# Windowed attention in a three-layer kernel: scores computed with keys on the partitions, sums and normalisation by TensorE

## The chip, the cores and the metric

The kernel runs on the eight cores of one Trainium2 chip. Each core takes 2048 of the 16384 tokens, with 128 more on each side (T = 2304), and all cores run the same program on their own tokens; they exchange nothing. The metric is the device time in microseconds of the slowest core. TensorE (PE) multiplies, VectorE (DVE), ScalarE (ACT) and GpSimd (POOL) compute elementwise, SyncE (SP) and POOL issue the transfers.

## The reference

A residual stream x of shape (2, 8192, 1024) goes through half a mixture layer, an attention layer, and the mixture layer again:

```
x = x + 0.5 * ffn(layernorm(x))      # x_ + x_ @ W[argmax(x_ @ gate)], 8 experts of 1024x1024
x = x + attention(layernorm(x))
x = x + 0.5 * ffn(layernorm(x))
```

Attention has 16 heads of 64, rotary position embedding, and a window: query i sees keys i-128 to i+128.

```
scores = q @ k.T / 8 + bias          # bias: 0 within the window, -inf outside
attn   = softmax(scores, axis=-1)
out    = (attn @ v) @ Wout + bout
```

## The kernel before, in words

x stays in SBUF the whole time, features on the partitions (x_sb, 8 blocks of 128 features). Three phases follow each other with a barrier between them: mixture, attention, mixture. The change is in the attention phase alone.

Attention goes over four quarters of 512 queries (`for Q`), each with 768 keys. A quarter computes its layer norm statistics, v, q and k (bf16, q and k with features on the partitions, two heads in one block of 128), and then the loop of 32 slots at L849 (4 query tiles of 128 by 8 pairs of heads). After the loop the output projection runs on TensorE ("pss<-attnq_at,wbufB_at") and DVE adds it to x. The loop waits at its start for the last of k by DVE, and the projection waits at its start for all of ACT: nothing of the quarter before or after runs beside the loop, except weight transfers.

A slot is one query tile of one pair of heads: 128 queries by 384 keys, twice. Its work is a pipeline over the steps i of the loop. In one step the queues receive, in this order:

- ACT, slot i-2: the exponential of both heads from PSUM (pss) to fp32 (p32), 128x384 each, with the sum over the keys of each query as the accumulator (lr2), L857.
- TensorE, slot i: for each head a 384-column matmul that writes the window's bias through the identity, and a 384-column matmul of the query block (weights, 64 rows) with the keys, L873 to L882. It waits for the exponentials of slot i-2, whose PSUM it reuses.
- DVE, slot i-3: reciprocal of the sums, and two multiplications p32 to bf16 pn_bf, L887 to L900.
- TensorE, slot i-4: six transposes of pn_bf into PSUM (pspt), L908.
- ACT, slot i-5: copy of pspt to pt_sb, L919.
- TensorE, slot i-6: six value matmuls of 64 columns of weights and 128 columns of data into pso, L933; the heads take the two halves of the output partitions.
- ACT, slot i-7: cast of pso to attnq4, L951.

Every engine works its queue in order. A wait stands in the queue ahead of the instruction that needs it (`b.wait`, L77), and is left out where the engine has already waited for a later value of the same semaphore. Each buffer but pss has two copies (pr = j % 2); pss has two per head. The order is written out by hand, no scheduler moves anything.

Of the kernel before, what the change touches and what calls it, by code (L numbers as in the profile page):

```python
# [157 lines left out]
def build_program(cfg: CFG, phases=("ffn0", "attn", "ffn1")):  # L158
# [13 lines left out]
    biasq_d = nc.dram_tensor("biasq", [128, 3 * 384], F32, kind="ExternalInput").ap()  # L172
    out_d = nc.dram_tensor("outT", [D, cfg.own], F32, kind="ExternalOutput").ap()
# [20 lines left out]
    biasq_sb = sbuf("biasq_sb", [128, 3 * 384], BF16)  # L194
    ones_bf = sbuf("ones_bf", [128, 1], BF16)
# [14 lines left out]
    b.dma("pool", "dpl", biasq_sb[:], biasq_d[:])  # L210
    init_pl = b.count["dpl"]
# [364 lines left out]
    def emit_attn():  # L576
        with ExitStack() as ats:
# [54 lines left out]
            p32 = sb("p32", [128, 2 * 768], F32)  # L632
            pn_bf = sb("pn_bf", [128, 2 * 768], BF16)
            pt_sb = sb("pt_sb", [128, 2 * 768], BF16)
            nm2 = sb("nm2", [128, 4], F32)
            nm2s = sb("nm2s", [128, 4], F32)
            lr2 = sb("lr2", [128, 4], F32)
            rc2 = sb("rc2", [128, 4], F32)
# [92 lines left out]
            for Q in range(cfg.nq):  # L731
# [89 lines left out]
                with ExitStack() as pscope:  # L821
                    ps_s = pscope.enter_context(
                        nc.psum_tensor(f"pss{Q}", [128, 2048], F32))
                    ps_pt = [pscope.enter_context(
                        nc.psum_tensor(f"pspt{pp}{Q}", [128, 768], BF16))
# [8 lines left out]
                    Bcnt = [0] * n  # L834
                    Ccnt = [0] * n
                    Dcnt = [0] * n
                    Ecnt = [0] * n
                    Fcnt = [0] * n
                    Gcnt = [0] * n
                    Hcnt = [0] * n  # L840
                    Xd = [0] * n
# [7 lines left out]
                    for i in range(n + 8):  # L849
                        j = i - 2  # L850
                        if 0 <= j < n:
                            pr = j % 2
                            b.wait("act", "pe", Acnt[j])
                            if j >= 2:
                                b.wait("act", "dve", Dcnt[j - 2])
                            for jh in range(2):
                                Ccnt[j] = b.actv(  # L857
                                    p32[:, pr * 768 + jh * 384:
                                        pr * 768 + (jh + 1) * 384],
                                    ps_s[:, (2 * pr + jh) * 512:  # L860
                                         (2 * pr + jh) * 512 + 384],
                                    AF.Exp, bias=negc[:, 0:1],
                                    scale=0.125,
                                    accum=lr2[:, 2 * pr + jh:2 * pr + jh + 1])
                        if i < n:
                            qi, hp = slots[i]
                            bsel = bsel_of(i)
                            if i >= 2:
                                b.wait("pe", "act", Ccnt[i - 2])
                            for jh in range(2):  # L870
                                hb = jh * 64
                                sb2 = ((i % 2) * 2 + jh) * 512
                                b.mm(ps_s[:, sb2: sb2 + 384], idb[:],  # L873
                                     biasq_sb[:, bsel * 384:(bsel + 1) * 384],
                                     True, False)
                                Acnt[i] = b.mm(
                                    ps_s[:, sb2: sb2 + 384],
                                    q_sb[hb:hb + 64, hp * cfg.qown + qi * 128:
                                         hp * cfg.qown + (qi + 1) * 128],
                                    k_sb[hb:hb + 64, hp * R + qi * 128:  # L880
                                         hp * R + qi * 128 + 384],
                                    False, True)  # L882
                        j = i - 3
                        if 0 <= j < n:
                            pr = j % 2
                            b.wait("dve", "act", Ccnt[j])
                            c = b.recip(rc2[:, 2 * pr:2 * pr + 2],  # L887
                                        lr2[:, 2 * pr:2 * pr + 2])
                            b.wait("dve", "dve", c)
                            if j >= 2:  # L890
                                b.wait("dve", "pe", Ecnt[j - 2])
                            for jh in range(2):
                                Dcnt[j] = b.ts(
                                    "dve",
                                    pn_bf[:, pr * 768 + jh * 384:
                                          pr * 768 + (jh + 1) * 384],
                                    p32[:, pr * 768 + jh * 384:
                                        pr * 768 + (jh + 1) * 384],
                                    rc2[:, 2 * pr + jh:2 * pr + jh + 1],
                                    ALU.mult)  # L900
                        j = i - 4
                        if 0 <= j < n:
                            pr = j % 2
                            b.wait("pe", "dve", Dcnt[j])
                            if j >= 2:
                                b.wait("pe", "act", Fcnt[j - 2])
                            for kb in range(6):
                                Ecnt[j] = b.tr(  # L908
                                    ps_pt[pr][:, kb * 128:(kb + 1) * 128],
                                    pn_bf[:, pr * 768 + kb * 128:  # L910
                                          pr * 768 + (kb + 1) * 128],
                                    idb[:])
                        j = i - 5
                        if 0 <= j < n:
                            pr = j % 2
                            b.wait("act", "pe", Ecnt[j])
                            if j >= 2:
                                b.wait("act", "pe", Gcnt[j - 2])
                            Fcnt[j] = b.cp("act",  # L919
                                           pt_sb[:, pr * 768:(pr + 1) * 768],  # L920
                                           ps_pt[pr][:])
                        j = i - 6
                        if 0 <= j < n:
                            pr = j % 2
                            qi1, hp1 = slots[j]
                            b.wait("pe", "act", Fcnt[j])
                            if j >= 2:
                                b.wait("pe", "act", Hcnt[j - 2])
                            for jh in range(2):
                                h1 = hp1 * 2 + jh  # L930
                                hb1 = jh * 64
                                for kb in range(3):
                                    Gcnt[j] = b.mm(  # L933
                                        ps_o[pr][hb1:hb1 + 64, :],
                                        v_sb[:, (qi1 + kb) * 1024 + h1 * 64:
                                             (qi1 + kb) * 1024 +
                                             (h1 + 1) * 64],
                                        pt_sb[:, pr * 768 + jh * 384 +
                                              kb * 128:
                                              pr * 768 + jh * 384 +  # L940
                                              (kb + 1) * 128],
                                        kb == 0, kb == 2,
                                        tile_position=(0, hb1))
                        j = i - 7
                        if 0 <= j < n:
                            pr = j % 2
                            qi1, hp1 = slots[j]
                            b.wait("act", "pe", Gcnt[j])
                            if wout_pe:
                                b.wait("act", "pe", wout_pe)  # L950
                            Hcnt[j] = b.cp(  # L951
                                "act",
                                attnq4[:, hp1 * qtw + qi1 * 128:
                                       hp1 * qtw + (qi1 + 1) * 128],
                                ps_o[pr][:])
                    b.wait("pe", "act", b.count["act"])
                    wev = {0: 0, 1: 0}
# [95 lines left out]
def make_consts():  # L1053
# [5 lines left out]
    return ident, pswap  # L1059


def make_band_bias(left_edge, right_edge):
# [9 lines left out]
    out = np.ascontiguousarray(np.concatenate([band, first, last], axis=1))  # L1072
    for v in range(3):
        assert np.all(out[:, v * 384 + 128: v * 384 + 256] == 0.0)
# [67 lines left out]
```

How the kernel before makes its waits and increments, by code:

```python
    def emit(self, eng, fn, inc=None, n=1):  # L68
        if inc is None:
            self.ops[eng].append(fn)
            return 0
        self.count[inc] += n
        s = self.sems[inc]
        self.ops[eng].append(lambda E, fn=fn, s=s, n=n: fn(E).then_inc(s, n))
        return self.count[inc]
# [1 line left out]
    def wait(self, eng, sem, val=None):  # L77
        if val is None:
            val = self.count[sem]
        if val <= 0:
            return
        key = (eng, sem)
        if self.hw.get(key, 0) >= val:
            return
        self.hw[key] = val
        s = self.sems[sem]
        self.ops[eng].append(lambda E, s=s, v=val: E.wait_ge(s, v))
```

## Time and profile before

| | us |
|---|---|
| median of three runs (2577.45 to 2588.73) | 2582.03 |
| the profiled execution | 2580.0 |
| its span, slowest core (all cores 2564.3 to 2578.4) | 2578.4 |
| TensorE busy | 2050.0 |
| VectorE busy | 858.0 |
| ScalarE busy | 447.6 |
| GpSimd busy | 402.5 |

The profile is of one execution on the slowest core (core 6). The span runs from the first instruction to the last, and the remaining 1.6 us are around it. The two mixture phases take about 840 us each at the two ends, attention the time between. In the names, "pss<-k_sb_at,q_sb_at" is a matmul that reads k_sb and q_sb and writes pss, "128*128 128x384" its weights (rows*columns) and its output. Matmul records carry the instruction's whole duration, which overlaps the next one's; the spacing of their starts is what TensorE spends on each.

### The profile page before, as it was taken

Reading aid. Unit: us, or ns where it says so; the run is one execution under the profiler, and the core shown is the slowest. Engines: PE = TensorE matmul, PEld = TensorE weight load, DVE = VectorE, ACT = ScalarE, POOL = GpSimd, SP = SyncE. Lnnn points to the kernel's source line nnn. Section 1 sums busy time; section 2 is a strip of 40 time slices with the busy share of each in tenths; the row PEclk is TensorE's granted clock in tenths of the full one; section 3 lists DMA queues with packets and bytes.
Section 4 is the critical chain, followed back from the end, with each engine's and each line's share of the span. In section 5 each row is a group of like instructions: output and inputs, shape, how many; then the busy total and the mean of one; then the engine's idle time right before and its main releaser. Section 6 shows DMA issues by size and latency. Waiting matters only on the chain.

```text
span 2578.4 us, 27757 instructions; the slowest of 8 cores (2564.3 to 2578.4 us)
## 1 busy us (share of the span) xinstructions
PE 2050.0 (80%) x9754; PEld 1035.3 (40%) x9872; DVE 858.0 (33%) x1704; ACT 447.6 (17%) x1059; POOL 402.5 (16%) x511
## 2 busy tenths in 40 slices
PE   1695778989888389967977996898695989898972
PEld 0482223434446133423432442433482434343462
DVE  1203113232433444345234424523303233333232
ACT  1300000000000115512740461165300000000000
POOL 0000111514245200000000000000000115151543
PEclk9656989999999686578568657956656999999996
DMA  7003996445446652002001101201002554444565
GB/s 185 1 1 86 199 204 174 137 148 160 134 139 208 141 115 72 1 33 95 11 33 66 40 1 33 66 1 34 1 1 66 154 147 143 147 145 134 160 187 196
DMA packets 78117, 257.60 MB, mean 100 GB/s; under 512 B 9232, under 2 KB 20496, under 8 KB 73888
## 3 DMA queue, kind: packets, MB, share of 16 engines
q0 software_dynamic: 57648, 203.28, 28.9%
q1 hardware_dynamic: 20336, 52.55, 6.7%
q8 instruction: 83, 1.36, 0.2%
q14 instruction: 50, 0.41, 0.1%
HBM read 249.27 MB, written 33.63 MB: 110 GB/s over the span
## 4 chain that ended last, share of the span: by engine, by line
PE 72%; DMA 9%; DVE 9%; issue 3%; ACT 2%; POOL 2%; SPq 2%; DVEq 0%; POOLq 0%; ACTq 0%
PE pdf L93 35%; PE pss L93 11%; PE pq L93 5%; PE pgf L93 5%; PE pspt L98 4%; PE pv L93 3%; DMA webuff<-wexpT 3%; DMA webuff<-wexp_bf 3%; PE pbf L93 3%; PE pso L93 2%; SPq L150 2%; PE pba L93 1%; POOL uscrf L104 1%; DVE xc_at L104 1%; DVE qraw_at L104 1%
## 5 line engine op out<-in xcount | busy, mean ns | idle before, releaser
L93 PE MATMUL pdf<-lmbuff,webuff 128*128 128x512 bf16 (+1 forms) x5038 | 1041.7, 368 | 159.7 <-DVE lmbuff L104 85.2
L93 PEld LDWEIGHTS pdf<-lmbuff,webuff 128*128 128x128 bf16 x5120 | 509.8, 100 | 691.4 <-issue 216.5
L104 DVE TENSOR_TENSOR lmbuff<-xcf,mkbuff 128x1024 bf16<-128x1024 bf16 (+1 forms) x320 | 218.1, 691 | 683.3 <-PE pdf L93 665.3
L150 POOL DMA_DIRECT2D webuff<-wexp_bf x288 | 155.1, 539 | 990.3 <-PE pdf L93 820.8
L125 ACT CAST ev8f<-pdf 128x1024 bf16<-128x1024 f32 (+1 forms) x20 | 17.6, 930 | 1429.9 <-PE pdf L93 1429.9
L111 DVE TENSOR_SCALAR pn_bf_at<-p_at,rc_at 128x384 bf16<-128x384 f32 x256 | 96.1, 418 | 239.7 <-PE pspt L98 238.2
L141 ACT ACTIVATE p_at<-pss,negc_at 128x384 f32<-128x384 f32 x256 | 148.1, 591 | 36.0 <-PE pss L93 35.5
L93 PE MATMUL pss<-biasq_sb,idb 128*128 128x384 bf16 x256 | 128.3, 501 | 19.8 <-DVE k_sb_at L104 19.8
L93 PE MATMUL pss<-k_sb_at,q_sb_at 64*128 64x384 bf16 x256 | 127.6, 498 | 0.0
L93 PE MATMUL pgf<-gwT_sb,x_sb 128*128 128x8 f32 x576 | 123.2, 361 | 0.0
L93 PEld LDWEIGHTS pgf<-gwT_sb,x_sb 128*128 128x128 f32 x576 | 123.0, 333 | 0.0
L125 ACT COPY pt_sb_at<-pspt 128x768 bf16<-128x768 bf16 x128 | 102.7, 802 | 97.9 <-PE pso L93 89.8
L93 PE MATMUL pq<-xc_at,wbufA_at 128*128 128x256 bf16 (+1 forms) x512 | 99.8, 349 | 23.8 <-DVE q_sb_at L104 23.4
L98 PE MATMUL pspt<-idb,pn_bf_at 128*128 128x128 bf16 x768 | 105.1, 310 | 2.7 <-ACT pt_sb_at L125 2.7
L125 ACT CAST qraw_at<-pq 128x512 bf16<-128x512 f32 x96 | 49.5, 515 | 329.2 <-PE pq L93 292.6
L93 PE MATMUL pv<-wbufA_at,xc_at 128*128 128x512 bf16 x376 | 89.8, 402 | 19.6 <-DVE x_sb L104 15.9
L93 PE MATMUL p1f<-xb_g,ones_bf 128*1 128x512 bf16 (+1 forms) x80 | 35.5, 447 | 71.8 <-ACT xq_g L141 56.3
L141 ACT ACTIVATE xq_g<-x_sb 128x512 bf16<-128x512 f32 (+1 forms) x144 | 70.7, 550 | 118.7 <-DVE outq_at L111 51.2
L98 PEld LDWEIGHTS pspt<-idb,pn_bf_at 128*128 128x128 bf16 x768 | 71.6, 138 | 42.5 <-issue 42.5
L93 PEld LDWEIGHTS pq<-xc_at,wbufA_at 128*128 128x128 bf16 x512 | 52.6, 103 | 64.1 <-issue 33.8
L150 POOL DMA_DIRECT2D webuff<-wexpT x32 | 22.6, 709 | 357.0 <-PE pdf L93 306.4
L128 DVE CAST xb_g<-x_sb 128x512 bf16<-128x512 f32 (+1 forms) x144 | 49.0, 376 | 69.3 <-DMA gwT_sb<-gwT 48.7
(120 smaller groups left out, 1568.2 us busy)
## 6 DMA issues: line engine op xcount, KB each, us to landing
webuff<-wexp_bf POOLq DMA_DIRECT2D x288, 512.0 KB, 4.6
webuff<-wexpT POOLq DMA_DIRECT2D x32, 512.0 KB, 11.9
wexp_bf<-webuff SPq DMA_DIRECT2D x32, 512.0 KB, 9.1
wbufA_at<-wqkv_bf POOLq DMA_DIRECT2D x6, 2048.0 KB, 10.1
wbufB_at<-wqkv_bf POOLq DMA_DIRECT2D x6, 2048.0 KB, 9.9
x_sb<-xT SPq DMA_DIRECT2D x8, 1152.0 KB
mkbuff<-onehot_sc SPq DMA_DIRECT2D x64, 128.0 KB, 7.6
outT<-x_sb SPq DMA_DIRECT2D x8, 1024.0 KB, 12.1
```

What stands on the lines that cost most here:

```text
L93: E.matmul(a, b, c, start=st, stop=sp, tile_position=tp),
L98: "pe", lambda E, a=ps, b=in_, c=ident: E.transpose(a, b, c),
L104: eng, lambda E, o=out, x=a0, y=a1, op=op: E.tensor_tensor(o, x, y, op),
L111: lambda E, o=out, x=a0, s=s1, op=op: E.tensor_scalar(o, x, s, None, op),
L125: "act", lambda E, o=out, i=in_: E.copy(o, i), inc="act")
L128: eng, lambda E, o=out, i=in_: E.tensor_copy(o, i), inc=inc)
L141: E.activation(o, i, f, bias=b, scale=s, accum_out=a),
L150: eng, lambda E, o=out, i=in_: E.dma_start(o, i), inc=sem, n=16)
```

## The change

The scores are computed transposed, with the keys on the partitions, so that the exponentials can be used by the value matmuls without a transpose:

- For each head and each of the three key blocks of 128, a matmul has the key block as weights (64 rows, 128 columns) and the 128 queries as data. The bias is transposed on the host, and it is written through the identity for blocks 0 and 2 alone, since the middle block is all zeros.
- The exponentials go straight to bf16 pn_bf, which has four copies (s4 = j % 4), without an accumulator. The copy, the scaling and the transposes go.
- The sums over the keys are now over partitions: six matmuls with a column of ones as weights, three accumulated per head, into one row of 256 values in PSUM (ps_t).
- DVE copies that row to SBUF (srow) and takes the reciprocal in place.
- Two fp32 matmuls with one row of weights (hmask, ones for the 64 output partitions of one head) spread the reciprocals over the partitions into ps_t[:, 0:128].
- DVE copies this to tbuf and multiplies it with the value product: attnq4 = pso * tbuf. ACT's cast goes.
- The loop has 7 steps behind its last slot, before it had 8. At its end TensorE waits for DVE too. One more input, hmask (1x256 fp32), is loaded at the start of the program.

```diff
-                    for i in range(n + 8):
+                    for i in range(n + 7):
                         j = i - 2
                         if 0 <= j < n:
                             pr = j % 2
+                            s4 = j % 4
                             b.wait("act", "pe", Acnt[j])
-                            if j >= 2:
-                                b.wait("act", "dve", Dcnt[j - 2])
+                            if j >= 4:
+                                b.wait("act", "pe", Gcnt[j - 4])
                             for jh in range(2):
-                                    p32[...], ps_s[...], AF.Exp, bias=negc[:, 0:1], scale=0.125,
-                                    accum=lr2[:, 2 * pr + jh:2 * pr + jh + 1])
+                                    pn_bf[s4 ...], ps_s[...], AF.Exp, bias=negc[:, 0:1], scale=0.125)
...
-                                b.mm(ps_s[:, sb2: sb2 + 384], idb[:], biasq_sb[384 columns], True, False)
-                                Acnt[i] = b.mm(ps_s[:, sb2: sb2 + 384], q_sb[...], k_sb[384 columns], False, True)
+                                for kb in (0, 2):
+                                    b.mm(ps_s[128 columns of kb], idb[:], biasq_sb[block bsel * 3 + kb],
+                                         kb == 0, False)
+                                for kb in range(3):
+                                    Acnt[i] = b.mm(ps_s[128 columns of kb], k_sb[hb:hb + 64, block kb],
+                                                   q_sb[hb:hb + 64, 128 columns], False, kb == 2)
                         j = i - 3
-                            b.wait("dve", "act", Ccnt[j])      # reciprocal, two scalings
+                            b.wait("pe", "act", Ccnt[j])
                             if j >= 2:
-                                b.wait("dve", "pe", Ecnt[j - 2])
+                                b.wait("pe", "dve", Ecnt[j - 2])
+                            if j >= 4:
+                                b.wait("pe", "dve", Fp[j - 4])
+                            # six: ps_t[pr][0:1, 128 + jh * 128 ...] += ones_bf[:].T @ pn_bf[s4, jh, kb]
...
                         j = i - 4
-                            # six transposes of pn_bf, waits for Dcnt[j] and Fcnt[j - 2]
+                            b.wait("dve", "pe", Scnt[j])
+                            if j >= 2:
+                                b.wait("dve", "pe", Tcnt[j - 2])
+                            c = b.cp("dve", srow[pr], ps_t[pr][0:1, 128:384])
+                            Ecnt[j] = b.recip(srow[pr], srow[pr])
                         j = i - 5
-                            # ACT copy of ps_pt to pt_sb
+                            b.wait("pe", "dve", Ecnt[j])
+                            if j >= 2:
+                                b.wait("pe", "dve", Fp[j - 2])
+                            for jh in range(2):
+                                Tcnt[j] = b.mm(ps_t[pr][:, 0:128], hmask_sb[0:1, 128 of jh],
+                                               srow[0:1, 128 of pr, jh], jh == 0, jh == 1)
-                        j = i - 6
                             if j >= 2:
-                                b.wait("pe", "act", Hcnt[j - 2])
+                                b.wait("pe", "dve", Hcnt[j - 2])
                             # six value matmuls, Gcnt[j], now reading pn_bf[s4] in place of pt_sb[pr]
-                        j = i - 7
+                        j = i - 6
-                            Hcnt[j] = b.cp("act", attnq4[...], ps_o[pr][:])
+                            Fp[j] = b.cp("dve", tbuf[pr], ps_t[pr][:, 0:128])
+                            Hcnt[j] = b.tt("dve", attnq4[...], ps_o[pr][:], tbuf[pr], ALU.mult)
```

The operands are shortened here; their names and blocks are those of the code.

TensorE, in the middle of the loop, before: pss are the scores, pspt the transposes, pso the value product.

```order
L98 MATMUL pspt<-idb,pn_bf_at 128x128 x5
L93 MATMUL pso<-pt_sb_at,v_sb_at 64x128 x6
L93 MATMUL pss<-biasq_sb,idb 128x384 [waits act]
L93 MATMUL pss<-k_sb_at,q_sb_at 128x384
L93 MATMUL pss<-biasq_sb,idb 128x384
L93 MATMUL pss<-k_sb_at,q_sb_at 128x384
L98 MATMUL pspt<-idb,pn_bf_at 128x128 [waits dve]
```

TensorE at the same place of the changed program: pst holds the sums (1x128) and the spread reciprocals (128x128).

```order
L93 MATMUL pso<-pn_bf_at,v_sb_at 64x128 x5
L93 MATMUL pss<-biasq_sb,idb 128x128 [waits act]
L93 MATMUL pss<-biasq_sb,idb 128x128
L93 MATMUL pss<-q_sb_at,k_sb_at 128x128 x3
L93 MATMUL pss<-biasq_sb,idb 128x128 x2
L93 MATMUL pss<-q_sb_at,k_sb_at 128x128 x3
L93 MATMUL pst<-pn_bf_at,ones_bf 1x128 [waits dve]
L93 MATMUL pst<-pn_bf_at,ones_bf 1x128 x5
L93 MATMUL pst<-srow_at,hmask_sb 128x128 x2
L93 MATMUL pso<-pn_bf_at,v_sb_at 64x128 [waits dve]
```

In both, the first bias matmul of a step waits for ACT and stands directly behind the value matmuls of the step before. Where six transposes stood, six one-row sums and two broadcasts stand.

ACT, in the middle of the loop, before:

```order
L141 ACTIVATE p_at,lr_at<-pss,negc_at 128x384 [waits dve]
L141 ACTIVATE p_at,lr_at<-pss,negc_at 128x384
L125 COPY pt_sb_at<-pspt 128x768 [waits pe]
L125 CAST attnq_at<-pso 128x128
L141 ACTIVATE p_at,lr_at<-pss,negc_at 128x384 [waits dve]
```

ACT at the same place of the changed program:

```order
L141 ACTIVATE pn_bf_at<-pss,negc_at 128x384
L141 ACTIVATE pn_bf_at<-pss,negc_at 128x384 [waits pe]
L141 ACTIVATE pn_bf_at<-pss,negc_at 128x384
L141 ACTIVATE pn_bf_at<-pss,negc_at 128x384 [waits pe]
L141 ACTIVATE pn_bf_at<-pss,negc_at 128x384
```

The wait for DVE's scaling has become a wait for TensorE: it is the one for the value matmuls of the slot four earlier (Gcnt[j - 4]), and copy and cast are gone from ACT.

## Rows read from the trace of the kernel before

**Rows 1.** Page: TensorE's busy time; its granted clock in slices, tenths.

```profile
PE 2050.0 (80%) x9754; PEld 1035.3 (40%) x9872; DVE 858.0 (33%) x1704; ACT 447.6 (17%) x1059; POOL 402.5 (16%) x511
...
PEclk9656989999999686578568657956656999999996
```

**Rows 2.** Stretches, busy us: loop 1, loop 4, projection (PEclk is 0.50, 0.50, 1.00).

```profile
985.00:1082.00 97.00, 94.63 (x512) 40.77 (x514) 26.68 (x96) 67.79 (x192) 1.63 (x3) 0.50 0.09 27
...
1678.00:1774.00 96.00, 94.15 (x511) 40.43 (x511) 26.75 (x96) 67.77 (x192) 0.00 (x0) 0.50 0.00 1
1202.00:1207.00 5.00, 5.00 (x32) 2.90 (x30) 4.23 (x11) 1.83 (x4) 0.00 (x0) 1.00 0.01 3
```

**Rows 3.** Timeline (start, duration us), TensorE: first loop's begin and end.

```profile
985.13 0.48 PE L93 MATMUL pss<-biasq_sb,idb 128*128 128x384 bf16 x1 [5.22 <-DVE k_sb_at L104]
...
1082.15 0.63 PE L93 MATMUL pss<-attnq_at,wbufB_at 128*128 128x512 bf16 x1 [0.95 <-ACT attnq_at L125]
```

**Rows 4.** Groups, first loop: busy us, mean ns | idle, what ended it.

```profile
L98 PE MATMUL pspt<-idb,pn_bf_at 128*128 128x128 bf16 x192 | 26.3, 310 | 0.7 <-ACT pt_sb_at L125 0.7
...
L111 DVE TENSOR_SCALAR pn_bf_at<-p_at,rc_at 128x384 bf16<-128x384 f32 x64 | 24.0, 417 | 60.0 <-PE pspt L98 59.6 <-DVE rc_at L146 0.2
```

**Rows 5.** Timeline, first loop, one slot: TensorE and ACT.

```profile
1022.20 0.59 ACT L141 ACTIVATE p_at<-pss,negc_at 128x384 f32<-128x384 f32 x1
1022.26 0.82 PE L98 MATMUL pspt<-idb,pn_bf_at 128*128 128x128 bf16 x6
1022.66 0.22 ACT L141 ACTIVATION_READ_ACCUMULATOR p_at<-pss,negc_at 128x1 f32 x1
1023.01 0.54 PE L93 MATMUL pso<-pt_sb_at,v_sb_at 128*64 128x128 bf16 x6
...
1023.48 0.50 PE L93 MATMUL pss<-biasq_sb,idb 128*128 128x384 bf16 x1
...
1023.92 0.50 PE L93 MATMUL pss<-k_sb_at,q_sb_at 64*128 64x384 bf16 x1
...
1024.35 0.50 PE L93 MATMUL pss<-biasq_sb,idb 128*128 128x384 bf16 x1
...
1025.21 0.82 PE L98 MATMUL pspt<-idb,pn_bf_at 128*128 128x128 bf16 x6
```

**Rows 6.** Layer norm's one-column sums and copy: least/median/most ns.

```profile
L93 PEld LDWEIGHTS p1a<-xb_g,ones_bf x64: 79/79/128, 869.3 to 1568.6; 128*1 128x1 bf16 x64
...
L128 DVE COPY ameanr_at<-p1a x8: 411/544/680, 874.8 to 1569.5; 1x512 f32<-1x512 f32 x4, 1x256 f32<-1x256 f32 x4
```

**Rows 7.** Timeline, TensorE: fp32 matmuls with one row of weights.

```profile
886.05 2.68 PE L93 MATMUL pba<-ones,arstdr_at 1*128 1x1 f32 x12 [7.17 <-ACT arstdr_at L141]
...
889.16 1.19 PE L93 MATMUL pba<-arstdr_at,ones 1*128 1x512 f32 x1 [0.42 <-DVE rcolq_at L128]
890.14 1.05 PE L93 MATMUL pba<-arstdr_at,ones 1*128 1x512 f32 x1
...
892.93 0.76 PE L93 MATMUL pba<-arstdr_at,ones 1*128 1x256 f32 x1 [1.73 <-DVE srep_at L104]
893.48 0.63 PE L93 MATMUL pba<-arstdr_at,ones 1*128 1x256 f32 x1
```

**Rows 8.** Timeline, end of first loop: ACT and TensorE handing over.

```profile
1075.92 0.82 ACT L125 COPY pt_sb_at<-pspt 128x768 bf16<-128x768 bf16 x1
...
1076.85 0.56 PEld L98 LDWEIGHTS pspt<-idb,pn_bf_at 128*128 128x128 bf16 x6 [0.89 <-issue]
...
1077.61 0.54 PE L93 MATMUL pso<-pt_sb_at,v_sb_at 128*64 128x128 bf16 x6
...
1078.33 0.80 ACT L125 COPY pt_sb_at<-pspt 128x768 bf16<-128x768 bf16 x1 [0.56 <-PE pso L93]
```

**Rows 9.** Timeline, DVE: a 128x128 operation that reads PSUM.

```profile
1085.76 0.34 DVE L111 TENSOR_SCALAR outq_at<-pss,bout_sb 128x128 f32<-128x128 f32 x1
```

**Rows 10.** Timeline, TensorE: 256-column matmuls of the projection.

```profile
1201.74 0.82 PE L93 MATMUL pq<-xc_at,wbufA_at 128*128 128x256 bf16 x6
```

More of the change, by code:

```diff
@@ L885, in emit_attn @@
                             pr = j % 2
[L886 to L889 removed]
+                            s4 = j % 4
+                            b.wait("pe", "act", Ccnt[j])
                             if j >= 2:
[L891 removed]
+                                b.wait("pe", "dve", Ecnt[j - 2])
+                            if j >= 4:
+                                b.wait("pe", "dve", Fp[j - 4])
                             for jh in range(2):
[L893 to L900, printed above, removed]
+                                for kb in range(3):
+                                    Scnt[j] = b.mm(
+                                        ps_t[pr][0:1, 128 + jh * 128:
+                                                 128 + (jh + 1) * 128],
+                                        ones_bf[:],
+                                        pn_bf[:, s4 * 768 + jh * 384 +
+                                              kb * 128:
+                                              s4 * 768 + jh * 384 +
+                                              (kb + 1) * 128],
+                                        kb == 0, kb == 2)
                         j = i - 4
@@ L903, in emit_attn @@
                             pr = j % 2
-                            b.wait("pe", "dve", Dcnt[j])
+                            b.wait("dve", "pe", Scnt[j])
                             if j >= 2:
[L906 to L912, printed above, removed]
+                                b.wait("dve", "pe", Tcnt[j - 2])
+                            c = b.cp("dve",
+                                     srow[0:1, pr * 256: pr * 256 + 256],
+                                     ps_t[pr][0:1, 128:384])
+                            b.wait("dve", "dve", c)
+                            Ecnt[j] = b.recip(
+                                srow[0:1, pr * 256: pr * 256 + 256],
+                                srow[0:1, pr * 256: pr * 256 + 256])
                         j = i - 5
@@ L1071, in make_band_bias @@
         last[:, 256:384] = NEG
-    out = np.ascontiguousarray(np.concatenate([band, first, last], axis=1))
+    blocks = []
+    for tile in (band, first, last):
+        for kb in range(3):
+            blocks.append(np.ascontiguousarray(
+                tile[:, kb * 128:(kb + 1) * 128].T))
+    out = np.ascontiguousarray(np.concatenate(blocks, axis=1))
     for v in range(3):
-        assert np.all(out[:, v * 384 + 128: v * 384 + 256] == 0.0)
+        assert np.all(out[:, (v * 3 + 1) * 128: (v * 3 + 2) * 128] == 0.0)
     return out
```

103 lines of the change are left out of this document (58 added, 45 removed).

## The prediction

> **What bounds the kernel now.** I read the page first: TensorE is busy 80% of the span, no other engine above 33%, and the row of the granted clock falls to 5 to 6 tenths in four places of the middle [rows 1]. The change touches only those places: the slot loop of attention, once per quarter. So the second view is the table by stretches. In each of the four loops (the first and the last stand in the rows) TensorE is busy 98% of 97 us at a granted clock of 0.50, which is 1.2 GHz; in the projection just before, it is 1.00 [rows 2]. Third, the ends of one loop: the first bias matmul starts at 985.13 and the first matmul of the output projection at 1082.15, so 97.0 us for 32 slots (the same row of the last loop shows the same length), and the loop is entered and left through waits on another engine, with nothing beside it that could absorb a difference [rows 3]. A microsecond added here is a microsecond of the program. Fourth, the groups of one loop: ACT is busy 67.8 us of the 97, DVE 26.7, and DVE stands idle 59.6 us waiting for transposes [rows 2, 4]. Fifth, one slot in order of time. From one transpose burst (1022.26) to the next (1025.21) is 2.95 us, all of it matmuls without a gap: TensorE's work is the period, and ACT and DVE run beside it [rows 5].
>
> **Prices on TensorE, from that slot [rows 5].** Six transposes take 0.75 us to the next kind of matmul: five follow at 0.107 (128 columns at 1.2 GHz; (0.82-0.31)/5 with the form's 310 ns of rows 4), then 0.24. So between matmuls of one shape the weight load hides, and at a change of shape about 0.11 to 0.14 is left open. The 384-column matmuls say the same: 0.435 each ((1024.35 - 1023.48) / 2), of which 384 columns at 1.2 GHz are 0.32, and they alternate between 128 and 64 rows of weights, so each pays 0.11. Six value matmuls take 0.47 to the next start, because two run beside each other.
>
> **The change, part by part, for one slot.**
> Removed from TensorE: four 384-column matmuls (1.73) and six transposes (0.75). Removed from ACT: the copy (0.80), the cast and the two accumulator reads (0.22 each, half hidden) [rows 5, 8]. Removed from DVE: two scalings of 0.42 [rows 4]. What goes from ACT and DVE gives nothing by themselves, since TensorE was the period.
> Added, scores: ten 128-column matmuls, 2 bias and 3 keys for each head. Each head costs 0.107 + 0.220 + 0.107 + 0.107 + 0.217 (bias, bias to key, two keys, back to bias), the second one ends in 0.244: 1.54, against 1.73.
> Added, sums: six matmuls with one column of weights, 5 x 0.107 + 0.244 = 0.78. Their loads are short (79 ns in [rows 6]), so 0.107 stands.
> Added, broadcast of the reciprocals: two fp32 matmuls with one row of weights. The trace runs each such call as two instructions [rows 7]: 12 records for six calls. At 512 columns the two start 0.98 apart, at 256 columns 0.55, so 0.43 for 256 columns and, on that line, 0.34 for 128. Four instructions and a change of shape: 3 x 0.345 + 0.35 = 1.38. The 1-column form starts every 0.21, the bound from below (0.85 for four); the bound from above is that the load of about 0.33 stays open before each, 4 x 0.47 = 1.9. I take 1.38, because it lies on the line of the same form.
> Kept: value matmuls, 0.22 to the last start, 0.31 for it to end.
>
> **What waits.** The exponentials now write one of four buffers and wait for the value matmuls of the slot four earlier. In the program's order those are the last thing that TensorE does in step i-1, and the score matmuls of step i are the first thing of step i and wait for those exponentials. TensorE's queue is in order, so all of its work of step i stands behind: sums, broadcast, value matmuls. Before, ACT waited only for DVE's scaling of two slots earlier and ran beside TensorE. From slot 6 on the two therefore take turns. The turn costs: end of the last value matmul to ACT's start 0.18 (1077.61 + 0.54 to 1078.33), two exponentials 1.05 (the second can start where the accumulator read did, 0.46 behind the first, and takes 0.59), ACT's end to the next weight load 0.11 (1075.92 + 0.82 to 1076.85) [rows 5, 8].
> Period = 1.54 + 0.78 + 1.38 + 0.53 + 0.18 + 1.05 + 0.11 = 5.57 us against 2.95.
> DVE's part hides: copy of 1x256 at 0.41, reciprocal of the same row taken like it (four times that for a ceiling, 1.6), copy and product of 128x128 at 0.34 each, four waits of about 0.07: 1.8 us, at most 3.0, with a period and a half of cover [rows 5, 6, 9].
>
> At this place the Trainium skill has a rule against the change. "TensorE: Matmul & The Clock Gate", section Part 3: Packing small matmuls, says that a weight load overlaps a running matmul only when the row group differs. By it every one of the short matmuls would pay its load of about 0.10 (LDWEIGHTS here are 0.10 to 0.15). The row of the transposes contradicts it for full rows: six loads of one row group at 0.107 start to start. For the 64-row key blocks no row here shows it; by the rule the four key-to-key steps would add 0.42 per slot, 54 us in all.
>
> **The sum.** A quarter: steps 0 to 2 hold scores only, 3 x 1.54 = 4.6; steps 3 and 4 also sums, 2 x 2.32 = 4.6; 26 steps at 5.57 = 144.8; step 31 without a turn behind it 4.2; three steps without scores 7.9; two with broadcast and values 3.7; last evictions by DVE 1.2. Together 171.0, less 97.0 = 74.0, times four = +296 us. The extra mask transfer at the start (1 KB, ahead of the weight stream) is nothing. The profiled execution took 2580.0 us (span 2578.4); 2580 + 296 = 2876. The median of the three runs lies 2 us above it, so **2878 us**.
> Bounds: broadcast at its floor -0.53 per slot, -68 us over 128 slots: 2811. Broadcast at its ceiling +0.5 per slot (+66) and key loads open +0.42 (+54): about 3000.
>
> **Rivals.**
> 1. *The clock rises to 2.4 GHz in the loop.* Against it: four loops of 97 us, 98% busy, stayed at 0.50, and the loop is entered after 5.2 us of idleness [rows 2, 3]. The new loop has more idleness, not less. For it: nothing in the rows of the loop; only the projections run at 1.00. The same terms with half the stream times (256 columns follow at 0.11 there, (0.82-0.27)/5 [rows 10]) give about 2.3 of TensorE + 1.35 = 3.65 per step, 110 us per quarter: 2580 + 52 = 2632.
> The skill's same page, Part 1, says that sustained activity releases the throttle; the four loops do not follow that, and if the new loop did, this rival's 2632 is the time.
> 2. *The turn does not cost what I say, because TensorE finds other work.* Then the period is TensorE's own, 3.93, and the time 2580 + 4 x (128 - 97) = 2704. Against it: the queue is in order, and the order of the changed program puts the scores, with the wait, ahead of the rest.
> 3. *Not slower.* One mechanism: at 2.4 GHz the short matmuls stream at 0.054 with every load and change of shape hidden, and the fp32 instructions take 0.107. TensorE is then 1.7 with the end of its last matmul, the period 3.07, and the short first and last steps bring the quarter to 92.3 us: 2580 - 19 = 2561. It decides only from a period under 3.25 us. It needs the clock of rival 1 and no open load at all, where rows 5 show 0.11 at every change of shape.
> 4. *DVE becomes the bound*: the 1-partition reciprocal would have to take over 4 us more than a copy of the same size. At a chain of 6.5 us per slot the time is about 3000.
>
> **How the numbers follow.** Forecast 0.84; rival 1 0.06; rival 2 0.03; rival 3 0.03; rival 4 0.04. The forecast's own bounds, 2811 and 3000, are each built of extremes; I widen the low side, since the fp32 price and the overlap of shapes are the least known, and take 2780 to 2980. A measurement of this kernel tells 0.5%, 13 us, from no change. Slower 0.96, the same 0.02, faster 0.02 (rival 3, split with whatever falls near zero).
>
> **What would show it.** One slot of the changed loop repeats every 5.6 us; in each, TensorE stands idle about 1.4 us ahead of the first bias matmul, ended by ACT's exponentials, and ACT's first exponential is ended by value matmuls. Granted clock 0.50 in all four loops. The four fp32 instructions follow at about 0.34, the sums at 0.107, keys at 0.107. DVE waits for TensorE and nobody waits long for DVE. The output projection starts 171 us after the first bias matmul. A period under 4 with no idleness ahead of the scores would refute the turn; a clock of 1.00 would refute the sizes; a broadcast of 0.85 or 1.9 moves the time to an end of the range.

## The result and the profile after

The changed kernel takes 2847.44 us (median; 2843.56 to 2856.78) against 2579.99 (2577.05 to 2588.73) for the kernel before on the same chip: a ratio of 1.1037 with a 95% interval of 1.1018 to 1.1056. It is 10% slower, +267 us where 296 were forecast, and inside the range of 2780 to 2980. In some executions the cores of one die show a lower granted clock and take longer; the times and ratios here leave those out, so that scores last stands at 2698 us, where an expectation below quotes 2707, a median with two such executions in it.

The page of the changed kernel, busy times and granted clock in 40 slices:

```profile
PE 2180.0 (77%) x11152; PEld 1188.2 (42%) x11152; DVE 1080.9 (38%) x1832; ACT 311.1 (11%) x547; POOL 402.0 (14%) x512
...
PEclk9557999999996955695567656765565699999997
```

The first loop as a stretch (PE, PEld, DVE, ACT, POOL busy; granted clock 0.50, as in the other three), answering to [rows 2]:

```profile
994.00:1157.00 163.00, 124.61 (x831) 78.81 (x830) 82.68 (x128) 33.64 (x64) 1.62 (x3) 0.50 0.05 16
```

The first loop's first matmul and the first one behind the loop, answering to [rows 3]:

```profile
993.73 0.37 PE L93 MATMUL pss<-biasq_sb,idb 128*128 128x128 bf16 x2 [5.20 <-DVE k_sb_at L104]
...
1157.32 0.58 PE L93 MATMUL pss<-attnq_at,wbufB_at 128*128 128x512 bf16 x1 [0.71 <-DVE attnq_at L104]
```

The first loop takes 163.6 us, each of the other three 163.2, together 265 more than before; the span is 268.5 longer. So all but 3 us of the difference lie in the loops, as the sum assumed. TensorE is busy 76% of them, where it was 98%.

One slot of the first loop in order of time, answering to [rows 5]. It repeats every 5.29 us:

```profile
1022.03 0.54 PE L93 MATMUL pso<-pn_bf_at,v_sb_at 128*64 128x128 bf16 x6
...
1022.72 1.74 DVE L146 RECIPROCAL srow_at<-srow_at 1x256 f32<-1x256 f32 x1
1022.76 1.05 ACT L141 ACTIVATE pn_bf_at<-pss,negc_at 128x384 bf16<-128x384 f32 x2 [4.24 <-PE pso L93]
...
1023.96 0.37 PE L93 MATMUL pss<-biasq_sb,idb 128*128 128x128 bf16 x2 [1.39 <-ACT pn_bf_at L141]
...
1024.26 0.50 PE L93 MATMUL pss<-q_sb_at,k_sb_at 64*128 64x128 bf16 x3
...
1024.69 0.40 PE L93 MATMUL pss<-biasq_sb,idb 128*128 128x128 bf16 x2
...
1025.02 0.50 PE L93 MATMUL pss<-q_sb_at,k_sb_at 64*128 64x128 bf16 x3
...
1025.45 0.80 PE L93 MATMUL pst<-pn_bf_at,ones_bf 128*1 128x128 bf16 x6
...
1026.18 1.22 PE L93 MATMUL pst<-srow_at,hmask_sb 1*128 1x128 f32 x4
...
1027.33 0.54 PE L93 MATMUL pso<-pn_bf_at,v_sb_at 128*64 128x128 bf16 x6
```

The value matmuls end at 1022.57 (1022.03 + 0.54), ACT starts 0.19 later, its two exponentials take 1.05, the weight load of the first bias matmul starts 0.11 behind them, the matmul itself 0.04 after that, and TensorE has been idle for 1.39. Then everything else of the slot follows on TensorE without a gap. The waits of that loop, as engine, instruction, releaser, total us, times, longest:

```profile
ACT pn_bf_at L141 <- PE pso L93: 111.9, 26, 5.9
DVE srow_at L128 <- PE pst L93: 73.5, 29, 7.2
...
PE pss L93 <- ACT pn_bf_at L141: 36.1, 26, 1.4
```

26 times the scores wait for ACT, 1.4 us each, and 26 times ACT waits for the value matmuls. DVE waits for TensorE, and nobody waits for DVE in these steps. At the end of the loop, where steps hold no scores, DVE is the one without gaps:

```profile
1149.71 0.40 DVE L128 COPY srow_at<-pst 1x256 f32<-1x256 f32 x1
1150.22 1.74 DVE L146 RECIPROCAL srow_at<-srow_at 1x256 f32<-1x256 f32 x1
1151.89 0.21 DVE L128 COPY tbuf_at<-pst 128x128 f32<-128x128 f32 x1
1152.21 0.29 DVE L104 TENSOR_TENSOR attnq_at<-pso,tbuf_at 128x128 bf16<-128x128 f32 x1
1152.42 0.40 DVE L128 COPY srow_at<-pst 1x256 f32<-1x256 f32 x1
```

There a slot follows the last at 2.71 us (1149.71 to 1152.42): that is DVE's chain when it is full, and the reciprocal is 1.74 of it.

### The profile page after: what moved, and what is told of

It is laid out like the page before. It is cut to its first block, busy times and chain, and to the rows that moved or that the text cites. A ratio compares the mean times of both kernels' runs of the same rounds, so it can differ in the third digit from the quotient of the medians.

```text
span 2846.9 us, 30256 instructions; the slowest of 8 cores (2835.9 to 2846.9 us)
## 1 busy us (share of the span) xinstructions
PE 2180.0 (77%) x11152; PEld 1188.2 (42%) x11152; DVE 1080.9 (38%) x1832; ACT 311.1 (11%) x547; POOL 402.0 (14%) x512
## 3 DMA queue, kind: packets, MB, share of 16 engines
q8 instruction: 94, 1.54, 0.2%
## 4 chain that ended last, share of the span: by engine, by line
PE 69%; DMA 9%; DVE 8%; ACT 5%; issue 4%; POOL 2%; SPq 1%; DVEq 0%; ACTq 0%; POOLq 0%
PE pdf L93 29%; PE pss L93 9%; PE pst L93 8%; PE pq L93 5%; PE pgf L93 4%; ACT pn_bf_at L141 4%; PE pv L93 3%; DMA webuff<-wexpT 3%; DMA webuff<-wexp_bf 3%; PE pbf L93 2%; PE pso L93 2%; DMA wexp_bf<-webuff 2%; POOL uscrf L104 2%; SPq L150 1%; PE pba L93 1%
## 5 line engine op out<-in xcount | busy, mean ns | idle before, releaser
L146 DVE RECIPROCAL srow_at<-srow_at 1x256 f32<-1x256 f32 x128 | 222.8, 1741 | 13.2
L93 PE MATMUL pss<-biasq_sb,idb 128*128 128x128 bf16 x512 | 98.7, 296 | 164.5 <-ACT pn_bf_at L141 144.4
L141 ACT ACTIVATE pn_bf_at<-pss,negc_at 128x384 bf16<-128x384 f32 x256 | 134.6, 577 | 504.3 <-PE pso L93 447.7
L128 DVE COPY srow_at<-pst 1x256 f32<-1x256 f32 x128 | 52.6, 411 | 293.0 <-PE pst L93 293.0
L93 PE MATMUL pst<-srow_at,hmask_sb 1*128 1x128 f32 x512 | 155.7, 456 | 5.3 <-DVE tbuf_at L128 5.3
L93 PEld LDWEIGHTS pst<-srow_at,hmask_sb 1*128 1x128 f32 x512 | 118.2, 318 | 33.4 <-issue 33.4
L93 PE MATMUL pss<-q_sb_at,k_sb_at 64*128 64x128 bf16 x768 | 127.6, 302 | 0.0
L93 PEld LDWEIGHTS pss<-biasq_sb,idb 128*128 128x128 bf16 x512 | 34.5, 109 | 216.5 <-issue 216.5
L93 PE MATMUL pst<-pn_bf_at,ones_bf 128*1 128x128 bf16 x768 | 102.3, 306 | 1.2 <-DVE tbuf_at L128 1.2
```

The source lines that it names most:

```text
L93: E.matmul(a, b, c, start=st, stop=sp, tile_position=tp),
L128: eng, lambda E, o=out, i=in_: E.tensor_copy(o, i), inc=inc)
L141: E.activation(o, i, f, bias=b, scale=s, accum_out=a),
L146: "dve", lambda E, o=out, i=in_: E.reciprocal(o, i), inc="dve")
```

## The experiments

Each median below was taken with the kernel before on the same chip beside it (medians 2580 to 2586). "Slot" is the time from one slot's first bias matmul to the next one's in the middle of a loop: 2.95 before, 5.29 after.

| run | slot us | loop us | time us | ratio to before (95%) |
|---|---|---|---|---|
| changed kernel | 5.29 | 163.2 | 2847 | 1.104 (1.102 to 1.106) |
| five buffers | 3.86 | 126.0 | 2698 | 1.044 (1.042 to 1.046) |
| scores last | 3.86 | 125.6 | 2698 | 1.045 (1.043 to 1.048) |
| bf16 spread | 4.47 | 141.9 | 2766 | 1.071 (1.067 to 1.075) |
| before, with the turn | 4.57 | 139.6 | 2756 | 1.067 (1.065 to 1.069) |
| reciprocal twice | 5.29 | 170.1 | 2877 | 1.111 (1.101 to 1.121) |
| grouped scores | 4.76 | 145.5 | 2777 | 1.072 (1.062 to 1.081) |
| five buffers, bf16 spread, grouped | 3.14 | 106.4 | 2618 | 1.015 (1.013 to 1.017) |
| scores last, reciprocal twice | 4.31 | 144.5 | 2773 | 1.071 (1.068 to 1.074) |
| direct sums | 2.31 | 76.7 | 2503 | 0.966 (0.959 to 0.973) |
| direct sums, alternating keys | 1.26 | 46.7 | 2382 | 0.919 (0.913 to 0.926) |
| direct sums, grouped scores | 1.26 | 46.4 | 2379 | 0.921 (0.920 to 0.923) |

The theory (A) is that of the prediction: ACT and TensorE take turns, everything of a slot on TensorE stands in that turn, DVE is covered. The rival (B) is that the work itself, TensorE's extra matmuls or DVE's reciprocal, sets the slot, and the idleness only shows where a wait happens to stand.

**Five buffers.**

```diff
-            pn_bf = sb("pn_bf", [128, 4 * 768], BF16)
+            pn_bf = sb("pn_bf", [128, 5 * 768], BF16)
-                            if j >= 4:
-                                b.wait("act", "pe", Gcnt[j - 4])
+                            if j >= 5:
+                                b.wait("act", "pe", Gcnt[j - 5])
```

> The changed kernel with five copies of pn_bf in place of four, so that the exponentials wait for the value matmuls of the slot five earlier; nothing else differs. Theory A (TensorE and ACT take turns): in the changed kernel a slot is 5.29 us, of which 1.45 us lie between TensorE's last value matmul and its next bias matmul. The wait now ends one step earlier, the turn goes, and a slot is TensorE's own 3.84 us: 26 x 1.45 x 4 = -151 us, time about 2696. Theory B (the extra matmuls alone make the loop long, or DVE's reciprocal of 1.74 us does, and the idleness is only where the wait shows): little changes, 2800 or more. Under both it stays slower than the kernel before (2580).

Measured 2698 us, a slot of 3.86. TensorE in order of time:

```profile
1021.32 0.54 PE L93 MATMUL pso<-pn_bf_at,v_sb_at 128*64 128x128 bf16 x6
1021.78 0.40 PE L93 MATMUL pss<-biasq_sb,idb 128*128 128x128 bf16 x2
...
1025.17 0.54 PE L93 MATMUL pso<-pn_bf_at,v_sb_at 128*64 128x128 bf16 x6
1025.64 0.39 PE L93 MATMUL pss<-biasq_sb,idb 128*128 128x128 bf16 x2
```

The bias matmuls start 0.46 behind the value matmuls (1021.32 to 1021.78), not 1.93 as in the changed kernel. The turn was 1.43 us of each slot and 150 us of the time; what stays over the kernel before, 4.4%, is TensorE's own work, 3.86 against 2.95.

**Scores last.** The block of the score matmuls with its wait moves from the head of a TensorE step to its end; four buffers stay.

```diff
-                        if i < n:        # scores of slot i: first in the step
                         j = i - 3        # sums
                         j = i - 5        # spreading and value matmuls
+                        if i < n:        # scores of slot i: last in the step
```

> The changed kernel with four copies of pn_bf as they are, but in each step TensorE's score matmuls are issued behind the sums, the broadcast and the value matmuls instead of ahead of them. Theory A (an in-order queue with the waiting instruction at its head): the value matmuls that the exponentials wait for are now followed by the scores of the same step, ACT works beside them, and the slot falls to about 3.84 us, the time to about 2696, as with five buffers. Theory B (it is the number of buffers that matters, not the order): stays near 2847.

Measured 2698 us, slot 3.86: the same gain without a byte of memory. With four buffers it was the place of the waiting instruction in an in-order queue that made the turn; one more buffer or another place removes it.

**Before, with the turn.**

```diff
                             if j >= 2:
                                 b.wait("act", "dve", Dcnt[j - 2])
+                            if 4 <= j < n - 1:
+                                b.wait("act", "pe", b.count["pe"])
```

> The kernel before with one added wait: from slot 4 on, ACT's exponentials of a step wait for the last TensorE instruction of the step before. No matmul is added. Theory A: the same turn as in the changed kernel appears alone. End of the last value matmul 0.31, to ACT 0.19, two exponentials with accumulators 1.2, back to TensorE 0.11, less the 0.25 that the last matmul had anyway: +1.56 us per slot on 2.95, 27 steps x 4 = +169 us, time about 2749. Theory B (ACT's exponentials could be largely hidden behind other matmuls even so): under +50 us, below 2630.

Measured 2756 us, slot 4.57, +1.61 on 2.95:

```profile
1019.66 0.48 PE L93 MATMUL pss<-biasq_sb,idb 128*128 128x384 bf16 x1 [1.57 <-ACT p_at L141]
...
1021.37 0.82 PE L98 MATMUL pspt<-idb,pn_bf_at 128*128 128x128 bf16 x6
1022.12 0.54 PE L93 MATMUL pso<-pt_sb_at,v_sb_at 128*64 128x128 bf16 x6
1024.23 0.48 PE L93 MATMUL pss<-biasq_sb,idb 128*128 128x384 bf16 x1 [1.57 <-ACT p_at L141]
```

With no matmul added, the wait alone costs 172 us. The bias matmul now waits 1.57 for ACT, a little more than in the changed kernel, since these exponentials have accumulators.

**bf16 spread.** Mask and reciprocals in bf16, with a cast by DVE; the normalisation is less precise.

```diff
-                            Ecnt[j] = b.recip(srow[pr], srow[pr])
+                            c = b.recip(srow[pr], srow[pr])
+                            b.wait("dve", "dve", c)
+                            Ecnt[j] = b.cp("dve", srb[pr], srow[pr])
```

> The changed kernel with the mask row and the reciprocals in bf16 (DVE casts the row after the reciprocal), so that the two spreading matmuls are bf16. It changes the precision of the normalisation. In the changed kernel the four fp32 instructions take 1.15 us to the next matmul. Theory A (everything on TensorE is on the path, in turn with ACT): two matmuls at 0.107 and 0.244 take 0.35, so -0.80 us per slot, -102 us, time about 2745. Theory B (DVE's chain of copy, reciprocal and two more operations, 2.9 us and now 0.3 longer, sets the period): no gain or a small loss, 2847 or above.

Measured 2766 us, slot 4.47. The spreading matmuls now take 0.32 to the value matmuls instead of 1.15:

```profile
1023.62 0.39 PE L93 MATMUL pst<-srb_at,hmask_sb 1*128 1x128 bf16 x2
1023.94 0.54 PE L93 MATMUL pso<-pn_bf_at,v_sb_at 128*64 128x128 bf16 x6
```

The slot gained 0.83 (0.80 expected), but a loop only 21.3 us, which is 26 full steps; the steps without scores gained nothing, since DVE sets them. So 82 us and not 102.

**Reciprocal twice.**

```diff
+                            b.recip(sscr[0:1, :], srow[0:1, pr * 256: pr * 256 + 256])
                             Ecnt[j] = b.recip(
```

> The changed kernel with DVE's reciprocal of the 1x256 row computed twice, the first time into a scratch row that nothing reads. It adds 1.74 us to DVE's chain per slot, 2.9 to about 4.7 us of the 5.29 us period. Theory A (DVE is hidden by a period and a half of cover): no change, 2847 within 10 us. Theory B (the reciprocal, far dearer than forecast, is part of the path): up to +1.74 x 128 = +223 us, at half of it +110.

Measured 2877 us, against 2847 for the changed kernel (the intervals of the two ratios overlap, 1.101 to 1.121 and 1.102 to 1.106, so what follows goes by the loops of the two profiles). The slot is unchanged at 5.29, and DVE still stands idle in it:

```profile
1024.31 0.41 DVE L128 COPY srow_at<-pst 1x256 f32<-1x256 f32 x1 [0.89 <-PE pst L93]
1024.82 1.74 DVE L146 RECIPROCAL sscr_at<-srow_at 1x256 f32<-1x256 f32 x1
1026.49 1.68 DVE L146 RECIPROCAL srow_at<-srow_at 1x256 f32<-1x256 f32 x1
...
1029.60 0.41 DVE L128 COPY srow_at<-pst 1x256 f32<-1x256 f32 x1 [0.89 <-PE pst L93]
```

The copies are 5.29 apart (1024.31 to 1029.60), with 0.89 of idleness left before each. But a loop is 6.9 us longer, 28 over the four: the steps without scores, where DVE's chain is full. Theory A holds for the full steps; "no change" was wrong for the others.

**Scores last, reciprocal twice.** The edits of the runs scores last and reciprocal twice together. (The same question put with five buffers in place of the moved scores, with about 2805 us expected, has no answer: the scratch row does not fit into SBUF beside them.)

> The changed kernel with the scores issued last in each step (measured alone: a slot of 3.86 us, 2707 us) and the reciprocal computed twice. Theory A (DVE works beside TensorE up to the period and no further): its chain is 2.95 + 1.67 = 4.62 us, above 3.86, so DVE sets the period: about 4.6 us, +79 us in the 26 full steps of four loops and +27 in the steps without scores, time about 2810. Theory B (the chain can stretch over two steps without cost): 2707 to 2740.

Measured 2773 us, slot 4.31:

```profile
1033.76 0.40 DVE L128 COPY srow_at<-pst 1x256 f32<-1x256 f32 x1
1034.26 1.74 DVE L146 RECIPROCAL sscr_at<-srow_at 1x256 f32<-1x256 f32 x1
...
1038.07 0.40 DVE L128 COPY srow_at<-pst 1x256 f32<-1x256 f32 x1
```

DVE goes from copy to copy in 4.31 without idleness: it sets the slot. My 4.62 was too long, because the 2.95 in it held waits; the full chain is 2.71, as the end of the loop had shown, plus 1.6. The time lies between the two expectations, and DVE's lack of idleness decides for A.

**Grouped scores.** For a slot, four bias matmuls, then the six key matmuls.

```diff
                             for jh in range(2):
                                 for kb in (0, 2):      # bias
+                            for jh in range(2):
                                 for kb in range(3):    # keys
```

> The changed kernel with the score matmuls of a slot in another order: the four bias matmuls of both heads first, then the six key matmuls. The same matmuls, two changes between 128-row and 64-row weights fewer. Theory A (a change of shape leaves 0.137 us open, and TensorE's work is on the path): -0.27 us per slot, -35 us, about 2812. Theory B (the open load is hidden by the wait for ACT or by other loads): no change.

Measured 2777 us, slot 4.76, twice the expected gain (0.53, not 0.27):

```profile
1022.75 0.58 PE L93 MATMUL pss<-biasq_sb,idb 128*128 128x128 bf16 x4 [1.39 <-ACT pn_bf_at L141]
1023.27 0.51 PE L93 MATMUL pss<-q_sb_at,k_sb_at 64*128 64x128 bf16 x6
```

The six key matmuls take 0.51 to the end of the last, where three of one head alone took 0.50 in the changed kernel. With both heads' keys behind each other, the ones in rows 0 to 63 and those in rows 64 to 127 run beside each other. That is the other 0.26, and no theory had it.

**Five buffers, bf16 spread and grouped scores together.**

> The changed kernel with five copies of pn_bf, bf16 spreading matmuls and grouped scores together. The three gains measured alone were 1.43, 0.83 and 0.53 us per slot of 5.29. Theory A (each took its part off TensorE's side of the period, DVE's chain of 2.95 us, here with one more cast 3.3 us, lies just under it): TensorE would be at 2.50 us, below the 2.95 of the kernel before, but DVE becomes the period at about 3.3 us: time about 2625, still slower than before. Theory B (the gains add, DVE stays hidden): period 2.50, time about 2545, faster than before.

Measured 2618 us, slot 3.14. DVE in order of time:

```profile
1016.87 0.40 DVE L128 COPY srow_at<-pst 1x256 f32<-1x256 f32 x1
1017.38 1.74 DVE L146 RECIPROCAL srow_at<-srow_at 1x256 f32<-1x256 f32 x1
1019.22 0.28 DVE L128 CAST srb_at<-srow_at 1x256 bf16<-1x256 f32 x1
```

It has no gap: copy, reciprocal, cast, copy, product take 3.14. From 1000 to 1080 us TensorE waits 26 times for DVE's copy to tbuf, 15.9 us in all. With the turn and the dear matmuls gone, the changed normalisation is still 1.5% slower than the kernel before, now by DVE: a reciprocal of 256 values on one partition costs 1.74 us.

**Direct sums.** The sums use 64 columns of ones and stand next to the value matmuls, one head on each half of the output.

```diff
+    ones64 = sbuf("ones64", [128, 64], BF16)
+                                    Scnt[j] = b.mm(
+                                        ps_t[pr][jh * 64:jh * 64 + 64, 0:128],
+                                        ones64[:], pn_bf[s4, jh, kb],
+                                        kb == 0, kb == 2,
+                                        tile_position=(0, jh * 64))
+                            # value matmuls as they were, in the same step, i - 3
+                            Fp[j] = b.recip(tbuf[pr], ps_t[pr][:, 0:128])      # i - 4
+                            Hcnt[j] = b.tt("dve", attnq4[...], ps_o[pr][:], tbuf[pr], ALU.mult)
-                            # one-row sums, row copy, one-row reciprocal, hmask matmuls, copy to tbuf
```

> A version meant to beat both: the changed kernel in which the sums use 64 columns of ones as weights, one head on each half of the output partitions, so that they arrive already spread; the fp32 matmuls, the row copy and the mask row go, DVE takes the reciprocal of 128x128 from PSUM and multiplies. Value matmuls follow the sums in the same step, so the exponentials wait for a slot whose values were done two steps earlier, and no turn arises. Theory A: TensorE per slot 1.49 for scores, twelve 64-column matmuls in pairs at 0.107 and 0.14 for the change of shape, 0.78: 2.27 us against 2.95 before, 78 us per quarter against 97, time about 2504. DVE 1.4 us (reciprocal 128 columns at 6.8 ns each). Theory B (sums with 64 columns do not run in pairs, or the 128-lane reciprocal costs more than its columns): period 2.9 or more, 2580 or slower.

Measured 2503 us, slot 2.31, 3.4% faster than the kernel before. TensorE and DVE:

```profile
1020.70 0.54 PE L93 MATMUL pst<-pn_bf_at,ones 128*64 128x128 bf16 x6
...
1021.02 0.54 PE L93 MATMUL pso<-pn_bf_at,v_sb_at 128*64 128x128 bf16 x6
1021.43 0.96 DVE L146 RECIPROCAL tbuf_at<-pst 128x128 f32<-128x128 f32 x1 [0.95 <-PE pso L93]
...
1021.49 0.39 PE L93 MATMUL pss<-biasq_sb,idb 128*128 128x128 bf16 x2
```

Six sums take 0.32 (1020.70 to 1021.02), six value matmuls 0.47 (to 1021.49), and nothing has to be spread. DVE's reciprocal of 128x128 takes 0.96, half of what 1x256 took. The stretch of the first loop has TensorE busy 73.7 of 76 us and the clock at 0.50:

```profile
994.00:1070.00 76.00, 73.74 (x704) 43.21 (x702) 39.40 (x63) 33.67 (x64) 1.62 (x3) 0.50 0.11 34
```

**Direct sums, alternating keys.** Four bias matmuls, then the keys of the two heads in turn.

> The version before it with the scores in another order as well: four bias matmuls, then the key matmuls alternating between the two heads, whose weights stand in rows 0 to 63 and 64 to 127. Theory A (two matmuls in different rows run beside each other, as two in different columns do): keys 3 x 0.107 + 0.14, scores 1.02 in place of 1.49, period 1.80, time about 2440. Theory B (they follow one another): only the two changes of shape are saved, period 2.0, time about 2470.

Measured 2382 us, slot 1.26. The pairs came, and so did something that no theory had, the full clock. Here is the first loop of this version from 8 us after its start:

```profile
1001.00:1038.00 37.00, 31.59 (x626) 22.19 (x620) 33.45 (x59) 28.37 (x54) 0.00 (x0) 1.00 0.05 20
```

The granted clock is 1.00, 2.4 GHz. Before it rose, the slot was 1.77 at 1.2 GHz (998.45 to 1000.22), near the 1.80 that was expected; right behind the rise it was 1.06:

```profile
998.45 0.61 PE L93 MATMUL pss<-biasq_sb,idb 128*128 128x128 bf16 x4
...
1000.22 0.61 PE L93 MATMUL pss<-biasq_sb,idb 128*128 128x128 bf16 x4
...
1001.60 0.40 PE L93 MATMUL pss<-biasq_sb,idb 128*128 128x128 bf16 x4
...
1002.66 0.40 PE L93 MATMUL pss<-biasq_sb,idb 128*128 128x128 bf16 x4
```

Further on in the loop DVE goes without a wait:

```profile
1020.59 0.95 DVE L146 RECIPROCAL tbuf_at<-pst 128x128 f32<-128x128 f32 x1
...
1021.64 0.29 DVE L104 TENSOR_TENSOR attnq_at<-pso,tbuf_at 128x128 bf16<-128x128 f32 x1
1021.85 0.95 DVE L146 RECIPROCAL tbuf_at<-pst 128x128 f32<-128x128 f32 x1
```

The reciprocals are 1.26 apart with the product between them, where TensorE had needed 1.06; DVE is the bound now.

**Direct sums, grouped scores.** As before it, but the keys of one head stand behind those of the other.

> Direct sums and grouped scores, the key matmuls of one head behind those of the other, not alternating. Theory A (the pairs form by themselves, as they did in the grouped run, where six key matmuls started within 0.20 us): the same as the alternating version, 2382 within 10 us, with the granted clock at 1.00 in the loop after its first 8 us. Theory B (the alternation is what makes the pairs): period about 2.0, time about 2470, clock 0.50.

Measured 2379 us, slot 1.26, clock 0.91 to 0.92 over whole loops. The pairs form by themselves; the alternation is not needed. The two orders take the same time within their intervals, 7.9% under the kernel before (0.9214, 0.9198 to 0.9231).

## Why the prediction was right

**The turn** was the main step, and it held: end to ACT 0.19 (forecast 0.18), exponentials 1.05 (1.05), back 0.11 (0.11). Three runs show it as a cause: two ways to remove it save 1.43 us a slot, and its wait alone, in the kernel before, costs 1.61.

**The terms on TensorE.** From the rows of the slot, with the forecast in brackets: scores 1.49 (1.54), sums 0.73 (0.78), spreading 1.15 (1.38), values to their end 0.54 (0.53). The 0.04 from the first weight load to its matmul was not in the sum. The slot is 5.29 and not 5.57; 26 x 4 x 0.28 = 29 us, the whole miss. The mis-sized term is the spreading. I put its fp32 instruction of 128 columns at 0.345, on a line through 256 and 512 columns. The four instructions of one slot, the first two and the last two:

```profile
1026.18 0.79 PE L93 MATMUL pst<-srow_at,hmask_sb 1*128 1x128 f32 x2
...
1026.77 0.63 PE L93 MATMUL pst<-srow_at,hmask_sb 1*128 1x128 f32 x2
```

One of them lasts 0.42, so the second starts 0.37 behind the first (0.79 - 0.42), but the third and the fourth only 0.21 behind the one before. From the fourth to the value matmuls it is 0.35, as forecast. The 256- and 512-column rows of [rows 7] have two instructions each, so they show only the step from a first to a second. Their slope alone, 0.43 for 256 columns, gives 0.21 for 128; the rest of the line, 0.12, is paid at the first step of a burst and not at each of three. The 1-column form starts every 0.21 as well, so the floor was the nearer row; whether columns or weight loads set the 0.21 here, no run separates.

**Key loads.** By the Trainium skill ("TensorE: Matmul & The Clock Gate", section Part 3: Packing small matmuls) a weight load overlaps running matmuls only where the row group differs, so that the loads of one head's keys would stay open. From the first key matmul of a head to the next bias matmul are 0.43 us (1024.26 to 1024.69) for three keys, of which a change of shape has 0.24, so the keys start 0.10 apart: their loads are hidden for 64 rows too, and the trace disagrees with that rule. The same section of the Trainium skill says that matmuls in different tiles of the array run concurrently; the grouped run agrees with that (six keys in 0.51), and the prediction did not draw on it.

**The clock** stayed at 0.50, as forecast (rival 1 wrong for this kernel). That it can rise in this loop, the last two versions show. The pairs of key matmuls alone do not bring it: the loops of grouped scores stayed at 0.51, and those with all three edits at 0.52 to 0.53.

**DVE.** The reciprocal of 1x256 is 1.74 us, four times what I took and above the ceiling of 1.6 that I gave. I had priced it like a copy: the kernel before has no reciprocal but one of 128x2, at 0.16. The chain is 2.7, not 1.8, though still under the 3.0 that I gave as the most. It was covered anyway in the full steps: the second reciprocal left the slot alone. In the steps without scores, which I had left to TensorE at 2.63, DVE sets 2.71 each; that these two numbers lie so close is luck. Rival 4 needed a chain longer than the slot and had no part in the result; but DVE is what bounds the repair with all three edits, at 3.14.

**Rival 2** (no turn) was priced at 2704; the two versions without the turn took 2698 each. **Rival 3** did not come about.

## What to carry to other kernels

When a producer's buffer wait is moved to another consumer, write down for both in-order queues in which step that consumer's instruction stands: if it is last in one step, and the first instruction of the next waits for what that buffer holds up, the two engines take turns. Here one more buffer, or another place in the queue, gave all 1.43 us of a slot back. A row of sums on one partition is dear twice, in fp32 spreading matmuls and in a reciprocal that uses one lane; sums made with 64 columns of ones cost six paired matmuls and arrive where they are needed. And put matmuls of one shape side by side: each change of shape left 0.14 us open here.

## What was not expected of the hardware

- DVE's reciprocal costs by the column, whatever the number of partitions: 128x2 took 0.16 us in the kernel before, 128x128 0.96, 1x256 1.74, so 6.2 to 6.4 ns for each column more, where a copy of 1x256 took 0.41 in all.
- Matmuls with 64 rows of weights in different halves of the array run beside each other without being issued in turn: six in 0.51 us against three in 0.50.
- A loop with TensorE busy 97% of the time stayed at 1.2 GHz for its whole 76 us (direct sums), and one with 85% (31.6 of 37 us) was granted 2.4 GHz. Which property of the work decides it was not isolated; between direct sums and the two versions that got the full clock only the order of the scores differs.
